# Signs written by ScalarE and differences on TensorE in a graph network's counting stage, and shorter gathers of padding

**Profile.** One profiled execution on the slowest core, in us unless ns is written; L12 is line 12 of the kernel. 1 busy time (PEld: TensorE's weight loads), 2 busy tenths in 40 slices (PEclk: granted clock), 3 DMA queues, 4 the chain that ended last, 5 costly groups with the idle time before them and its releaser, 6 DMA issues. The chain is left out here.

```text
span 11081.4 us, 162542 instructions
## 1 busy us (share of the span) xinstructions
PE 7020.0 (63%) x25019; PEld 4159.5 (38%) x25019; DVE 6217.4 (56%) x9707; ACT 3962.7 (36%) x7639; POOL 7464.0 (67%) x7215
## 2 busy tenths in 40 slices
PE   6813344566767676767676767635778887775544
PEld 2412222343444454545454545423334343232222
DVE  7813488787444444444444444435764444556786
ACT  0101122455333333333333333303544343555554
POOL 5747687565767676767676767676657676654565
PEclk9955566777766667767676667656879999997666
DMA  6665677777222222222222222336767776664222
GB/s 97 116 63 118 136 218 212 208 234 207 75 70 77 70 77 70 78 70 77 70 77 70 78 69 77 84 92 162 213 194 226 206 228 211 215 227 142 101 93 74
DMA packets 1226912, 1435.48 MB, mean 130 GB/s; under 512 B 603828, under 2 KB 850978, under 8 KB 1226719
## 3 DMA queue, kind: packets, MB, share of 16 engines
q1 hardware_dynamic: 721567, 949.06, 29.3%
q0 software_dynamic: 230464, 233.91, 11.2%
q10 hardware_dynamic: 274800, 251.76, 7.5%
HBM read 904.37 MB, written 561.04 MB: 132 GB/s over the span
## 5 line engine op out<-in xcount | busy, mean ns | idle before, releaser
L844 POOL DMA_INDIRECT G<-tab,I x3600 | 3452.9, 959 | 1366.2 <-issue 1077.8
L877 DVE TENSOR_TENSOR_SCAN ST<-K,ST,psT 64x512 f32<-64x512 bf16 x900 | 1144.1, 1271 | 570.7 <-PE psT L926 509.3
L926 PE MATMUL psT<-ident,M 128*64 128x128 f32 x3600 | 791.2, 380 | 842.9 <-issue 754.9
L1230 POOL DMA_INDIRECT G<-tab,idx_src_gl x800 | 975.5, 1219 | 369.5 <-issue 249.2
L1630 POOL DMA_INDIRECT G<-tab,idx_src_gf x800 | 786.7, 983 | 463.2 <-issue 243.4
L926 PEld LDWEIGHTS psT<-ident,M 128*64 128x64 f32 x3600 | 522.5, 153 | 1085.6 <-issue 993.2
L1240 POOL DMA_INDIRECT out_y<-SR,IO x400 | 552.9, 1382 | 414.2 <-issue 367.1
L859 DVE TENSOR_TENSOR M<-G,a_src 128x256 f32<-128x256 f32 x900 | 358.5, 425 | 837.7 <-DMA G<-tab,I 824.0
L1818 DVE TENSOR_TENSOR_SCAN ST<-KW,ST,psG 64x512 f32<-64x512 bf16 (+1 forms) x300 | 384.8, 1283 | 612.0 <-ACT psG L1743 566.5
L933 PE MATMUL psB<-ident,ST 64*128 64x64 f32 x3600 | 638.0, 311 | 56.6 <-issue 56.6
L933 PEld LDWEIGHTS psB<-ident,ST 64*128 64x128 f32 x3600 | 497.6, 209 | 441.3 <-issue 441.3
(11 more groups left out here) (261 smaller groups left out, 16594.7 us busy)
## 6 DMA issues: line engine op xcount, KB each, us to landing
tab<-SR ACTq DMA_DIRECT2D x550, 256.0 KB
X<-state_X SPq DMA_DIRECT2D x200, 512.0 KB, 6.5
TOT<-totT SPq DMA_DIRECT2D x300, 256.0 KB, 5.2
state_X<-XO SPq DMA_DIRECT2D x150, 512.0 KB
K<-maskF SPq DMA_DIRECT2D x450, 128.0 KB, 2.9
G<-tab,I POOLq DMA_INDIRECT x3600
tab<-SR SPq DMA_DIRECT2D x200, 256.0 KB
XS<-state_X SPq DMA_DIRECT2D x100, 512.0 KB
```

The source lines that it names most:

```text
L844: nc.gpsimd.indirect_dma_start(out=G[:, u, q, :], out_offset=None, in_=tin[:, :], in_offset=bass.IndirectOffsetOnAxis(ap=I[:, u, q:q + 1], ...
L877: nc.vector.tensor_tensor_scan(out=ST[:, u, h * HALF:(h + 1) * HALF], data0=K[:, u, h * HALF:(h + 1) * HALF], data1=psT[h][0:D, :], initia ...
L926: last = nc.tensor.transpose(psT[h][0:D, :].rearrange("f (p j) -> f j p", j=QJ)[:, j, :], M[:, h * QJ + j, :], ident[:])
L1230: nc.gpsimd.indirect_dma_start(out=G[:, u, q, D:P], out_offset=None, in_=tab[tab_in][:, :], in_offset=bass.IndirectOffsetOnAxis(ap=idx_all ...
```

**Old kernel.**

| what | value |
|---|---|
| median of three runs | 11,076.29 us (11,075.61 to 11,082.15) |
| profiled execution, time | 11,083.18 us |
| profiled execution, span | 11,081.4 us |
| mean granted TensorE clock | 0.732 |
| busy: TensorE, VectorE, ScalarE, GpSimd | 63%, 56%, 36%, 67% |

**Task.**

```python
def _gcn_conv(x, W, b, src, dst, norm):
    h = x @ W
    msgs = h[src] * norm[:, None]
    return jax.ops.segment_sum(msgs, dst, num_segments=x.shape[0]) + b
...
deg = segment_sum(ones, dst_with_loops)              # layer 0; norm = dis[src] * dis[dst]
...
norm_src = jnp.clip(deg_out, 1.0) ** (-0.5)          # layer 1; deg_out counts src, deg_in counts dst
norm_dst = jnp.clip(deg_in, 1.0) ** (-0.5)
for _ in range(10):
    msg = (h * norm_src[:, None])[src]
    agg = segment_sum(msg, dst)
    h = (1.0 - ALPHA) * (agg * norm_dst[:, None]) + ALPHA * h0
...
x = _layernorm(x + L0_gnn(x))          # two graph convolutions
x = _layernorm(x + L1_gnn(x))          # ten propagation steps
x = _layernorm(x + L2_gnn(x, attr))    # three message layers
x = _layernorm(x + L3_gnn(x))          # attention with segment_max over dst
# x: (100000, 64) f32; src, dst: (50000,) int32, dst sorted; attr: (50000, 16) f32
```

**Change tried.** VectorE writes the high parts of the first list as steps (0 or 2) and not as one-hot values; those of the second list are written by ScalarE as signs (-1 or 1). The banks then hold sums of steps, and six f32 matmuls with two small difference matrices make counts of them after the loop. ScalarE's copies of turned rows move between the two halves of its ten sign writes, one half iteration later; the tile buffers go from four to five. The node table's second block of 68 partitions is stored as two pieces of 64 and one of four, and the copies of x go 2,496 rows at a time instead of 2,500. Gathers of the last supertile fetch 16 rows instead of 128, in every stage that gathers. The propagation stage reads its indices straight from the resident list, and its gather loop is unrolled. The last-layer stages clear a gather buffer where the direction is reversed. The diff, cut to its core (the same row limit is put on the other gathers):

```diff
+FULL = -(-N_EDGES // SUP)
+FEW = 16
+
+
+def rows_of(n):
+    return FEW if n >= FULL else P
...
-        UNR = 4
+        UNR = 5
...
                     early = HT + 2
-                    pieces = [(0, part) for part in range(4)] + [(1, part) for part in range(2)]
-                    assert 2 * (NS // 2 - early) == len(pieces)
+                    quarter = LO // 4
+                    pieces = [[(0, P, i * quarter, quarter)] for i in range(4)] + \
+                             [[(P, 64, i * 2 * quarter, 2 * quarter)] for i in range(2)]
+                    pieces[0].append((P + 64, HI - P - 64, 0, LO))
+                    assert 2 * (NS // 2 - early) == len(pieces) and HI > P + 64
...
-                    for i, (b, part) in enumerate(pieces):
+                    for i, piece in enumerate(pieces):
                         loads_of(early + i // 2, i % 2)
-                        parts, width = min(P, HI - b * P), LO // (4 if b == 0 else 2)
-                        some = slice(part * width, (part + 1) * width)
-                        sp.dma_start(node_table[b * P * LO:(b * P + parts) * LO, 0:NF]
-                                     .rearrange("(p l) f -> p l f", l=LO)[:, some, :],
-                                     ntab[0:parts, b * LO:(b + 1) * LO, :][:, some, :]).then_inc(stored, 16)
+                        for r0, parts, l0, width in piece:
+                            b, p0 = r0 // P, r0 % P
+                            sp.dma_start(node_table[r0 * LO:(r0 + parts) * LO, 0:NF]
+                                         .rearrange("(p l) f -> p l f", l=LO)[:, l0:l0 + width, :],
+                                         ntab[p0:p0 + parts, b * LO + l0:b * LO + l0 + width, :]).then_inc(stored, 16)
...
+                    nc.gpsimd.memset(step_up[:], 0.0)
+                    nc.gpsimd.memset(step_on[:], 0.0).then_inc(drawn, 1)
+                    pool.wait_ge(drawn, 1)
+                    nc.gpsimd.affine_select(out=step_up[:], in_=step_up[:], compare_op=ALU.not_equal, fill=-0.5,
+                                            base=0, pattern=[[1, P]], channel_multiplier=-1)
+                    nc.gpsimd.affine_select(out=step_on[:], in_=step_on[:], compare_op=ALU.not_equal, fill=0.5,
+                                            base=1 - P, pattern=[[1, P]], channel_multiplier=-1).then_inc(drawn, 1)
+                    pool.wait_ge(drawn, 2)
+                    nc.gpsimd.affine_select(out=step_up[:], in_=step_up[:], compare_op=ALU.not_equal, fill=0.5,
+                                            base=1, pattern=[[1, P]], channel_multiplier=-1).then_inc(drawn, 1)
...
                             hold(pool, (S["flipped"], freed2(t, u, 1)))
+                            r = rows_of(2 * t + u)
                             for q in range(2 * QJ):
                                 nc.gpsimd.indirect_dma_start(
-                                    out=G[:, u, q, 0:D], out_offset=None, in_=x[:, :],
-                                    in_offset=bass.IndirectOffsetOnAxis(ap=idx_dst[:, c + q:c + q + 1], axis=0),
+                                    out=G[0:r, u, q, 0:D], out_offset=None, in_=x[:, :],
+                                    in_offset=bass.IndirectOffsetOnAxis(ap=idx_dst[0:r, c + q:c + q + 1], axis=0),
...
-                                hold(pe, (S["onehot"], t * (4 * HC) + (c * 2 + k + 1) + CREDIT))
+                                hold(pe, (S["onehot"], t * (4 * HC) + (c * 2 + k + 1) + CREDIT),
+                                     *([(S["stepped"], t * (2 * HC) + steps_by(c, k) + CREDIT)] if by_scalar(c, k) else []))
...
+                    pe.wait_ge(drawn, 3)
+                    pe.wait_ge(steps_out, 4)
+                    for k in range(2):
+                        for b in range(2):
+                            last = nc.tensor.matmul(psH[k][b][:], step_up[:], sq[:, k, b * LO:(b + 1) * LO],
+                                                    start=True, stop=(b == 1))
+                            if b == 0:
+                                last = nc.tensor.matmul(psH[k][b][:], step_on[:], sq[:, k, LO:2 * LO], start=False, stop=True)
+                    last.then_inc(counts_ok, 1)
...
-                    XR = N_NODES // (2 * HT)
-                    assert N_NODES % (2 * HT) == 0
-
-                    def out_of_bank(t, copying):
-                        for u in range(2):
-                            for h in range(2):
-                                hold(act, (S["flipped"], made(t, u, h)), (S["kept"][u], kept_at(t)),
-                                     (S["attr_kept"][u], kept_at(t)))
-                                nc.scalar.copy(XT[:, u, h * HALF:(h + 1) * HALF], psX[h][0:AW, :]).then_inc(S["flip_read"], 1)
-                            hold(act, (S["flip_read"], made(t, u, 1)))
-                            act.dma_start(st["X0"][bass.DynSlice(2 * t + u, 1), 0:D, :].rearrange("s p e -> p (s e)"),
-                                          XT[0:D, u, :]).then_inc(S["kept"][u], 16)
-                            act.dma_start(attrT[bass.DynSlice(2 * t + u, 1), :, :].rearrange("s p e -> p (s e)"),
-                                          XT[D:AW, u, :]).then_inc(S["attr_kept"][u], 16)
-                            if copying:
-                                some = bass.DynSlice(t * (2 * XR) + u * XR, XR)
-                                act.dma_start(node_table[some, NF:NF + D], x[some, :]).then_inc(S["xcopied"][u], 16)
-
-                    with act.Fori(0, HT) as t:
-                        out_of_bank(t, True)
+                    XR = N_NODES // (2 * HT) // 16 * 16
+                    rest = slice(2 * HT * XR, N_NODES)
+
+                    def steps(t, u, some):
+                        for i in some:
+                            c = u * HC + i
+                            hold(act, (S["counted"], t * (4 * HC) + (2 * c + 2)))
+                            nc.scalar.activation(oh[:, c % UNR, 1, LO:LO + 2 * P], ramp[:, 0:2 * P], ACT.Sign,
+                                                 bias=less[:, 1, bass.DynSlice(t * (2 * HC) + c, 1)]
+                                                 ).then_inc(S["stepped"], 1)
...
+                        if copying:
+                            some = bass.DynSlice(t * (2 * XR) + u * XR, XR)
+                            act.dma_start(node_table[some, NF:NF + D], x[some, :]).then_inc(S["xcopied"][u], 16)
+
+                    def half_iteration(t, u, tp, up):
+                        steps(t, u, range(HC // 2))
+                        if tp is not None:
+                            out_of_bank(tp, up, True)
+                        steps(t, u, range(HC // 2, HC))
+
+                    act.preload_act_table_set("sqrt_and_others")
+                    act.wait_ge(split_ok, 1)
+                    act.dma_start(node_table[rest, NF:NF + D], x[rest, :]).then_inc(S["xcopied"][0], 16)
+                    half_iteration(0, 0, None, None)
+                    half_iteration(0, 1, 0, 0)
+                    with act.Fori(1, HT) as t:
+                        half_iteration(t, 0, t - 1, 1)
+                        half_iteration(t, 1, t, 0)
+                    out_of_bank(HT - 1, 1, True)
+                    act.wait_ge(S["counted"], 2 * NQ + CREDIT + DEEP)
+                    for b in range(2):
+                        nc.scalar.copy(sq[:, 1, b * LO:(b + 1) * LO], psH[1][b][:]).then_inc(steps_out, 1)
...
+                    nc.vector.tensor_scalar(less[:], hi[:], -1.0, -0.5, ALU.mult, ALU.add).then_inc(split_ok, 1)
                     with dve.Fori(0, HT) as t:
                         for n in range(2 * HC):
                             for k in range(2):
 
                                 hold(dve, (S["counted"], t * (4 * HC) + (2 * n + k + 1)))
                                 col = t * (2 * HC) + n
-                                nc.vector.tensor_scalar(oh[:, n % UNR, k, 0:LO], ramp[:], lo[:, k, bass.DynSlice(col, 1)],
-                                                        None, ALU.is_equal)
-                                nc.vector.tensor_scalar(oh[:, n % UNR, k, LO:LO + 2 * P], ramp[:, 0:2 * P],
-                                                        hi[:, k, bass.DynSlice(col, 1)], None,
-                                                        ALU.is_equal).then_inc(S["onehot"], 1)
+                                last = nc.vector.tensor_scalar(oh[:, n % UNR, k, 0:LO], ramp[:],
+                                                               lo[:, k, bass.DynSlice(col, 1)], None, ALU.is_equal)
+                                if not by_scalar(n, k):
+                                    last = nc.vector.tensor_scalar(oh[:, n % UNR, k, LO:LO + 2 * P], ramp[:, 0:2 * P],
+                                                                   hi[:, k, bass.DynSlice(col, 1)], 2.0, ALU.is_gt, ALU.mult)
+                                last.then_inc(S["onehot"], 1)
                     dve.wait_ge(S["counted"], 2 * NQ + CREDIT + DEEP)
```

(78 more changed lines are left out.)

**Predicted.** It took GpSimd's gathers and two late stores to bound the first stage, 3,600 gathers the nine passes; 84 + 17 - 8 + 22 + 29 + 10 = 154 us off gave 10,920 us, range 10,850 to 10,985.

**After the run.** Faster: a run takes 1.8% less time than it did.

| what | before | after |
|---|---|---|
| median of four runs each | 11,075.95 us (11,070.37 to 11,082.15) | 10,876.81 us (10,865.86 to 10,888.99) |
| ratio | | 0.982, 95% interval 0.9803 to 0.9837 |
| profiled execution, span | 11,081.4 us | 10,870.1 us |
| mean granted TensorE clock | 0.732 | 0.742 |

The kernel is 199 us faster, the profiled execution 211.3 us. The starts of the stages tell where.

What follows compares the result with a forecast made beforehand.

Steps and rivals of the forecast that it cites:

- The late stores: End of the first stage: two table stores of 68 partitions, made 64, hold later issues 13.41 us each, saving 84 us.
- Relief of VectorE: First stage: ScalarE takes 400 of 1,600 tile writes; a third of 126 ns back over 400 gathers, 17 us.
- The six difference matmuls: First stage: six f32 matmuls and their copies cost about 8 us, largely hidden behind the gathers.
- The index loads: Starts of the nine propagation passes: without the index load, 2.5 us saved a pass, 22 us.
- The short gathers: Last eight gathers of each pass, 16 rows: 0.4 us saved each, 29 us in nine passes; other stages 10 us.
- The way to slower: Counting: TensorE waits 3.6 us for signs in each of 40 half iterations, 144 us, kernel at 11,206 us; slower 0.02.

**Why the prediction was right, and what was mis-sized in it.**

The prediction of 10,920 us, faster, held: 10,876.81 us lies in its range and 43 us below its centre. The time came from three places: the gathers of the last, empty supertile (with 128 rows put back alone the kernel took 10,961 us, 85 us more), the shape of two table stores (with 68 partitions put back alone 10,945 us, 69 us more) and ScalarE's signs (with VectorE writing both lists alone 10,898 us, 21 us more). Together that is 175 of 199 us. The forecast sum was 154 us, and that it came so near is in part luck: the gathers of padding gave 46 us more than they were priced at, the stores 15 us less and the index loads, priced at 22 us, nothing that can be seen.

**The late stores** were said to give 84 us, from the 60.07 and 50.80 us for which the two stores of 68 partitions held up the issue behind them. The mechanism was right, the term too large: 69 us by time, 70.9 us by the stage's end. In the kernel with 68 partitions put back the holds measured 51.27 and 50.80 us instead of 12.70 and 11.87 us, a difference of 77.5 us. The 9 us between 60.07 and 51.27 were not the store's but the padding gathers': with their 128 rows put back alone the second-last hold rose from 12.70 to 21.84 us, with 128 different rows it was 12.96 us. And some 7 us go to the extra store of four partitions, since the issues ahead of these holds come that much earlier without it (605.21 against 612.33 us). That the slow store uses few DMA engines is in no row; its rate is, 11 GB/s with 68 partitions against 54 GB/s with 64. The Trainium skill's page "DMA: Bandwidth & Descriptors", section "Why a DMA increments its semaphore by 16 and not by 1", says that a DMA is spread over the largest number of engines up to 16 that divides the slowest dimension of both its sides, which makes 4 engines for 68 and 16 for 64. The holds agree in size: about four times as long for nearly the same bytes. By the same rule the copies of x would go over 16 engines with 2,496 rows instead of 10 with 2,500. With 2,500 rows put back alone the kernel took 10,875.5 us, so here that is worth nothing.

**Relief of VectorE** was put at 17 us for faster gathers, and it measured 21 us: a gather took 997 ns with ScalarE's signs and 1,066 ns with VectorE writing everything, and the last gather of x started at 610.9 and 634.3 us. While the counting ran (100 to 480 us) it was 981 against 1,069 ns, behind it 945 against 949 ns. The prediction took a third of the gap of 126 ns between 1,085 ns and the 959 ns of the passes; the two runs differ by 69 ns, somewhat over half of it. The page "SBUF — State Buffer" of the Trainium skill, section "SBUF: two separate sides", says that GpSimd, which writes the descriptors of the DMAs it issues, can be locked out of a shared port by VectorE in some modes. The two means agree with that in sign, and no run here shows the port itself. The six difference matmuls, put at 8 us, were busy for 7.5 us; what they cost the kernel was not measured alone.

**The index loads** were said to give 2.5 us a pass, 22 us. They gave nothing that can be seen: with the loads gone but 128 rows kept, the nine passes took 4,776.5 us against 4,776.8 us before. The idle time at the nine starts fell by 8 us only (225.0 to 216.7): nearly all of it was the wait for the pass before, not for the load. The gathers' mean rose from 959 to 961 ns, which over 3,600 gathers takes 7 to 8 us back.

**The short gathers** are the step that failed. They fetch 16 rows instead of 128 for the last supertile, whose edges are all padding. They were priced as GpSimd's own time, at a guessed 0.4 us each in the passes, 39 us in all stages. That time fell by 0.1 us only (0.94 to 0.84 us), yet the gain was 85 us. What the sum left out is the time from the last gather to the use of its rows, on the path at the end of every pass: in the first pass 7.3 us before, 1.3 us after. The row was there to be seen: VectorE idle 6.64 us for the last supertile and 1.70 us for the one ahead of it, with the same 128 rows a gather. The reason is that all padding edges name one row of the table. With 128 rows put back but the padding pointed to different rows the use came after 1.6 us, and the kernel took 10,898 us instead of 10,961: 63 us of the 85 hang on the one row, not on the number of rows.

**The way to slower**, TensorE waiting for signs through ScalarE's copies in each half iteration, did not come: in a half iteration after the change ScalarE was away for 3.8 us, and TensorE's forty matmuls ran 8.80 us without a gap. In all forty half iterations together TensorE waited 10.1 us in front of these matmuls, against 9.8 us before.

Some 24 us of the 199 stay without a cause shown: the parts put back one by one add up to what the first stage gained, but behind the passes executions with the same code there differ by up to 28 us, and single profiles cannot divide the gain there. The two graph convolutions, 10.8 us shorter after the change, took 1,443 to 1,452 us with each of the four parts put back alone, against 1,462.0 us before: none of the four brings that back.

**What to carry to other kernels.**

Price a gather of padding by its landing, not by the issuing engine's time alone, and look at the last one of a stage, where nothing hides it; point padding indices to different rows, or fetch fewer of them. Before a store of many small records is blamed on bytes, compare it with a neighbour of nearly the same size and another partition count: 68 partitions held the next issue for 51 us here, 128 for 13 us. Work moved to an idle engine can pay on a third one: ScalarE's signs made GpSimd's gathers faster, and the stage followed those.

**What the runs showed of the hardware that was not expected.**

- Eight gathers of 128 times the same row landed 6.5 to 7.3 us after the last of them was through, eight of 128 different rows after 1.6 us. In the edge stage, whose table is another one, VectorE waited 13.02 us for the one row before, 15.22 us with 128 rows of it put back alone, and 5.84 us with different rows.
- GpSimd's own time for a gather hardly depends on its rows: about 0.94 us for 128 and 0.84 us for 16.
- A store of 32-byte records from 68 partitions moved 11 GB/s with nothing else in transfer, one from 64 partitions 54 GB/s.
- ScalarE takes 501 ns for a sign tile of 128x256 f16 (partly overlapped), VectorE 296 ns for a step tile of that shape. The move paid although ScalarE is the slower of the two.
